# Delta-rule decoder layer on eight cores: diagonal grams by four heads at a time into four quarters of one bank, raw rows a quarter as wide

## The chip, the cores and the metric

One Trainium2 chip, all eight of its cores. Cores 2b and 2b+1 work on sequence b of four: the first has tokens 0 to 255, the second 256 to 511 (its state is built up over the whole sequence, and a flag clears what the first must not see). The metric is the device time of the slowest core in microseconds; the same program runs on every core, and no core waits for another.

## The reference

```python
def step(St, inp):                       # one token, every head: St is 128 x 128
    q_t, k_t, v_t, a_t, b_t = inp
    err = jnp.einsum('bhvk,bhk->bhv', St, k_t) - v_t
    St = a_t[..., None] * St - (b_t[..., None] * err)[..., None] * k_t[:, :, None, :]
    o_t = jnp.einsum('bhvk,bhk->bhv', St, q_t)
    return (St, o_t)
...
q = silu(_dconv_causal(x @ Wq, cqw, cqb)); k = ...; v = ...      # 16 heads of 128, 4 taps
a = jax.nn.sigmoid(x @ Wa + ba); beta = jax.nn.sigmoid(x @ Wb + bb)
o = _delta_rule(q, k, v, a, beta)        # scan over 512 tokens
...
x = x + _L0_attn_ref(_layernorm(x), ...)                 # the delta rule
x = x + _L0_xattn_ref(_layernorm(x), ctx_2048, ...)      # linear attention over 1024 context rows
x = x + _L0_ffn_ref(_layernorm(x), ...)                  # gated MLP, 512 -> 1408 -> 512
```

All in float32. Everything that the change touches lies in the delta rule.

## The kernel before, in words

The delta rule runs over four windows of 128 tokens. A window is four groups of 32 tokens (TS), so there are 16 groups, G = 0 to 15; a group is four chunks of 8 tokens (CH), N = 4G + ck. Windows 0 and 1 only build up state, and work on keys alone ("narrow", `groups_width` 1); in windows 2 and 3 each token has a key and a query side by side ("wide", width 2, so G = 8 to 15). `slab(w)` builds the program in slices: the slab of window w runs its scan, and in the gaps of the scan TensorE makes the projections and convolutions of window w+1 (`project`, in ticks). The slab -1 is the prologue (projection of window 0 alone), slab 3 has the context keys and values of the cross attention in the gaps.

Inside a chunk VectorE solves for the 8 tokens one after the other (`step`, lines 1540 and 1543): it multiplies one row of the chunk's 8 x 8 gram of keys (and queries) by the error and subtracts. Those rows come from `gs`, which holds them spread over all 128 partitions, already multiplied by decays on GpSimd (`decayed_rows`, line 1296). A chunk ends in a `node`: TensorE transposes the updates (910), ScalarE copies them (1170), TensorE multiplies (919), VectorE takes the product off the next chunk (1583, 1595).

The grams reach `gs` by a chain with three DMA legs, once per group, for the group that comes next:

- ScalarE packs the keys of the next group (`pack_keys`, kC), TensorE makes the "diag" tiles (`diagonals`, line 898): for each chunk one matmul of 128 x 128 (16 heads x 8 tokens against the same, two columns each if wide), though only the 16 diagonal 8 x 8 blocks of it are used. Four matmuls of float32, each of which the trace shows as two records. A narrow group fills one PSUM bank of 512 columns, a wide one two banks.
- ScalarE copies each bank to `stage` (1170), SyncE writes `stage` to memory as `raw_rows` (`rows_to_memory`, line 616), 128 rows of 513 or 1026 numbers.
- When that has landed SyncE issues seven or eight small DMAs from memory to memory (`pack_rows`, 629), one for each row t of the 8 x 8 blocks, which pick the diagonal blocks out with a pitch of one row and one block; `packed_rows` is the result.
- When these have landed SyncE loads a chunk's rows to all partitions (`spread_rows`, 642), one chunk per DMA.

The order is written out by hand. A group's program is a list of slots: `("enter",)`, then for each chunk `("step", ck, 0..7)` and `("node", ck)`. Tables say at which slot each engine does a side job: `DIAG_AT`, `ROWS_OUT_AT`, `ROWS_PACKED_AT`, with one entry for groups whose next group lies in the same window (WITHIN) and one for the last group of a window (BORDER). Each engine walks the slots by itself and waits only on semaphores, so on SyncE a slot fixes nothing but the order of its DMAs. At `("step", 2, 7)` of group 11 SyncE also loads the first output weights (`first_wo`, 678: 11 DMAs of 256 KB).

The PSUM tiles of the scan share three banks in rotation (`work`, `Ring`): a tile may be written when the tile three places before it in the list has been emptied.

Of the kernel before, what the change touches and what calls it, by code (L numbers as in the profile page):

```python
# [30 lines left out]
CH = 8  # L31
# [109 lines left out]
for _st in range(NST):  # L141
# [26 lines left out]
                  BORDER: {("step", 2, 6): range(0, 4), ("node", 2): range(4, CH)}}  # L168
# [21 lines left out]
def scan_tiles(G, slot):  # L190
# [16 lines left out]
    if slot == DIAG_AT[rows_of_next(G)] and not last:  # L207
        tiles += [(("diag", G + 1, i), "A") for i in range(groups_width(G + 1))]
# [126 lines left out]
def delta_rule_phase(nc, sh, x, flag, wall, wb, chan, bb, wo, lnwb, ctx_in, w6, wfeat, rows3, cols_in, mask_in):  # L335

    with ExitStack() as ctx:
# [16 lines left out]
        stage = sb("stage", [P, 2 * COLS + 2])  # L354
        raw_rows = nc.dram_tensor("raw_rows", (P, 2 * COLS + 2), F32, kind="Internal").ap()
# [126 lines left out]
        def gram_dst(name):  # L482

            if name[0] == "diag":
                return stage[:, name[2] * COLS:(name[2] + 1) * COLS]
            if name[0] == "gramL8":
                return mL8[:]
            if name[0] == "gram32":
                return mL32[:, 2 * name[2]:].rearrange("p a b -> p (a b)")
            return mL16[:].rearrange("p a b -> p (a b)")  # L490
# [43 lines left out]
        def slab(block, w):  # L534
# [60 lines left out]
            def _(sp):  # L595
# [15 lines left out]
                def rows_to_memory(G, first=0, last=NCK):  # L611

                    sp.wait_ge(work_by["A"], ring.count(("diag", G, groups_width(G) - 1)))
                    qw = groups_width(G)
                    cols = slice(first * P * qw, last * P * qw + qw)
                    sp.dma_start(raw_rows[:, cols], stage[:, cols]).then_inc(rows_out, 16)

                def pack_rows(G, steps, first=0, last=NCK):
# [4 lines left out]
                    for t in steps:  # L623
# [3 lines left out]
                        src = bass.AP(raw_rows.tensor, first * P * qw + t * pitch + t * qw + 1, [[P * qw, last - first], [CH * (pitch + qw), NH], [1, m]])  # L627
# [96 lines left out]
            def _(pe):  # L724
# [161 lines left out]
                def diagonals(name, G):  # L886

                    out = bank(name)
                    if name[2] == 0:
                        pe.wait_ge(keys_packed, G + 1)  # L890
                        if G % NG == 0:

                            pe.wait_ge(heads_ready, heads_by(G // NG))
                            pe.wait_ge(values_ready, heads_by(G // NG))
                    qw = groups_width(G)
                    for i in range(NCK // qw):
                        ck = NCK // qw * name[2] + i
                        last = mm(out[:, i * P * qw:(i + 1) * P * qw], kC[:, ck], view(kbq, of_group(G) * 2 + ck * CH * qw, [TS * qw, NH], [1, CH * qw]),
                                  start=True, stop=True)
# [123 lines left out]
            def _(act):  # L1023
# [112 lines left out]
                def empty(name):  # L1136
# [17 lines left out]
                    elif kind == "diag":  # L1154
# [3 lines left out]
                        dst = stage[:, name[2] * COLS:(name[2] + 1) * COLS]  # L1158
# [945 lines left out]
```

## Time and profile before

| | us |
|---|---|
| median of 3 runs | 1171.84 (1165.03 to 1229.02) |
| the profiled execution, its own time | 1171.2 |
| span of its slowest core, core 7 | 1169.1 |
| spans of the other cores | 1149.3 to 1165.1 |

```profile
PE 911.0 (78%) x5460; PEld 785.0 (67%) x5460; DVE 727.2 (62%) x2247; ACT 303.8 (26%) x778; POOL 549.4 (47%) x887
## 2 busy tenths in 40 slices
PE   2882488997878889767789887649988988578897
DVE  3670578897576786737788898936456656413221
POOL 1242475776455655634656665623757554200000
PEclk9996677886889997778898998758999899679899
```

The engines' rows cut the span into 40 slices of 29 us. The prologue fills the first three, the scan runs to about 1020 us, the token phase (cross attention and MLP) ends it. "PEclk" is the TensorE clock that was granted, in tenths of full speed. PE is TensorE at matmuls, PEld its weight loads, DVE is VectorE, ACT ScalarE, POOL GpSimd, SP SyncE. Dips of PE and DVE together, in slices 4, 18 and 27, are places where both wait.

### The profile page before, as it was taken

How to read it: one execution, taken by the hardware profiler on the slowest of the kernel's cores; microseconds unless marked ns; L12 is line 12 of the kernel's file. 1: busy time of each engine (PE TensorE's matmuls, PEld its weight loads, DVE VectorE, ACT ScalarE, POOL GpSimd, SP SyncE). 2: the span in 40 equal slices, each digit the busy share in tenths (PEclk: the TensorE clock that was granted, in tenths of full speed). 3: DMA queues.
4: the chain of work that ended last, by engine and by line, in shares of the span. 5: the costliest groups of instructions: out<-in, count | busy, mean ns of one | idle time of the engine just before them, and what ended most of it. 6: DMA issues, size and time to landing. Idle time of an engine off the chain costs nothing. (4 is left out here: it accounts for less than half of the span.)

```text
span 1169.1 us, 16180 instructions; the slowest of 8 cores (1149.3 to 1169.1 us)
## 1 busy us (share of the span) xinstructions
PE 911.0 (78%) x5460; PEld 785.0 (67%) x5460; DVE 727.2 (62%) x2247; ACT 303.8 (26%) x778; POOL 549.4 (47%) x887
## 2 busy tenths in 40 slices
PE   2882488997878889767789887649988988578897
PEld 2772477886878788666778776436777877336683
DVE  3670578897576786737788898936456656413221
ACT  1341123232223332213223332202233232103210
POOL 1242475776455655634656665623757554200000
PEclk9996677886889997778898998758999899679899
DMA  5864355663473755546647461375132121419000
GB/s 134 242 189 109 72 105 86 156 133 100 131 161 118 142 165 134 107 99 116 164 129 139 168 151 41 90 225 123 50 66 53 49 61 41 145 32 363 30 1 18
DMA packets 52122, 135.51 MB, mean 116 GB/s; under 512 B 12937, under 2 KB 29769, under 8 KB 46281
## 3 DMA queue, kind: packets, MB, share of 16 engines
q1 hardware_dynamic: 39049, 79.92, 28.7%
q10 hardware_dynamic: 12992, 54.56, 17.1%
q8 instruction: 44, 0.72, 0.3%
q14 instruction: 37, 0.30, 0.1%
HBM read 127.60 MB, written 7.08 MB: 115 GB/s over the span
## 5 line engine op out<-in xcount | busy, mean ns | idle before, releaser
L1540 DVE TENSOR_TENSOR tmp<-gs,ec 128x240 f32<-128x240 f32 (+7 forms) x480 | 121.6, 253 | 90.0 <-POOL gs L1296 76.6
L1296 POOL TENSOR_TENSOR gs<-gs,D 128x560 f32<-128x560 f32 (+1 forms) x64 | 120.7, 1886 | 72.2 <-DMA gs<-packed_rows 72.1
L1543 DVE TENSOR_TENSOR ec<-ec,tmp 128x240 f32<-128x240 f32 (+7 forms) x480 | 128.7, 268 | 16.5
L1340 POOL TENSOR_TENSOR mL<-mL,mask 128x128 f32<-128x128 f32 (+2 forms) x71 | 54.9, 777 | 153.6 <-ACT mL L1170 153.4
L772 PE MATMUL qkvb<-xnT,wt 128*128 128x131 f32 x576 | 96.3, 330 | 16.7 <-DMA wt<-in_wall 8.7
L1221 POOL TENSOR_TENSOR D<-D,A 128x32 f32<-128x32 f32 (+6 forms) x224 | 98.8, 441 | 15.0
L772 PEld LDWEIGHTS qkvb<-xnT,wt 128*128 128x128 f32 x576 | 90.7, 241 | 21.1 <-issue 10.0
L772 PE MATMUL ag<-xnT,wt 128*128 128x128 f32 x672 | 99.9, 300 | 0.0
L772 PEld LDWEIGHTS ag<-xnT,wt 128*128 128x128 f32 x672 | 93.0, 214 | 3.6 <-issue 1.2
L772 PE MATMUL yacc<-xnT,wt 128*128 128x131 f32 x576 | 81.0, 290 | 9.8 <-DMA wt<-in_wall 7.5
L772 PEld LDWEIGHTS yacc<-xnT,wt 128*128 128x128 f32 x576 | 75.1, 202 | 13.2 <-DMA wt<-in_wall 8.1
L1413 DVE SCALAR_TENSOR_TENSOR z<-qkvb,chan_s,z 128x128 f32<-128x128 f32 x240 | 70.6, 344 | 21.2 <-ACT z L1040 18.7
L1496 DVE TENSOR_TENSOR ec<-EO,F 128x128 f32<-128x128 f32 (+1 forms) x64 | 63.8, 997 | 29.1 <-POOL F L1287 21.2
L1348 POOL TENSOR_TENSOR ST<-ST,RR 128x512 f32<-128x512 f32 x56 | 58.9, 1070 | 44.2 <-PE work L856 44.0
L935 PE MATMUL work<-Kn,UT 32*128 32x128 f32 x448 | 73.3, 312 | 3.8 <-DVE ST L1606 2.7
L1230 POOL TENSOR_TENSOR z<-z,sg 128x128 f32<-128x128 f32 x64 | 31.4, 491 | 93.7 <-ACT sg L1063 71.4
L935 PEld LDWEIGHTS work<-Kn,UT 32*128 32x128 f32 x448 | 62.4, 212 | 14.7 <-issue 5.5
L1413 DVE SCALAR_TENSOR_TENSOR z<-yacc,chan_s,z 128x128 f32<-128x128 f32 x240 | 70.6, 344 | 2.3
L1170 ACT ACTIVATE mL<-work 128x128 f32<-128x128 f32 (+2 forms) x71 | 32.1, 454 | 143.0 <-PE work L846 59.0
L870 PEld LDWEIGHTS work<-kbq,Sk 128*128 128x128 f32 x480 | 63.1, 215 | 0.2
L870 PE MATMUL work<-kbq,Sk 128*128 128x64 f32 (+1 forms) x480 | 62.9, 293 | 0.0
L919 PE MATMUL work<-mL,UTs 128*128 128x128 f32 (+1 forms) x128 | 39.3, 418 | 25.7 <-ACT UTs L1170 23.4
(227 smaller groups left out, 1768.0 us busy)
## 6 DMA issues: line engine op xcount, KB each, us to landing
wt<-in_wall ACTq DMA_DIRECT2D x32, 1280.0 KB, 7.8
gs<-packed_rows SPq DMA_DIRECT2D x32, 576.0 KB, 5.8
wt<-in_wall ACTq DMA_DIRECT2D x14, 768.0 KB, 7.0
gs<-packed_rows SPq DMA_DIRECT2D x32, 280.0 KB, 5.5
wt<-in_wall SPq DMA_DIRECT2D x10, 768.0 KB, 7.0
Wgu<-in_wgu SPq DMA_DIRECT2D x2, 2816.0 KB, 24.0
raw_rows<-stage SPq DMA_DIRECT2D x8, 513.0 KB, 7.7
bbc<-beta_rows SPq DMA_DIRECT2D x4, 1024.0 KB, 9.2
```

The source lines that it names most:

```text
L772: last = mm(out, wbufs[h % NBUF][:, k, wgt, :], xnT[:, k, first:], start=(k == 0), stop=(k == KT - 1))
L870: last = mm(out[:, o * qw * TS:(o + 1) * qw * TS], Sk[:, h % 4, h // 4, :], view(kbq, of_group(G) * 2 + h * TS * qw, [1, TS * qw]), start= ...
L919: last = mm(out[:, i * P * QW:(i + 1) * P * QW], UTs[:, i, :], later, start=True, stop=True)
L935: last = mm(out[:, i * DK:(i + 1) * DK], UT32[rows, i, :], Kn[rows, i, :], start=True, stop=True)
L1221: mul = lambda out, x0, x1: chain.link(nc.gpsimd.tensor_tensor(out, x0, x1, ALU.mult))
L1296: nc.gpsimd.tensor_tensor(g, g, view(D, N % 2 * ROWS, [1, n], [0, qw]), ALU.mult).then_inc(dg_ready, 1)
L1340: nc.gpsimd.tensor_tensor(dst, dst, own, ALU.mult).then_inc(masked, 1)
L1348: nc.gpsimd.tensor_tensor(s, s, view(RR, (G % 2 * NH + p0) * (NCK + 1) + NCK, [NCK + 1, n], [0, DK]), ALU.mult).then_inc(state_decayed, 1)
L1413: ins = nc.vector.scalar_tensor_tensor(zj, raw(h, j, tap), chan_s[:, h, j * TAPS + tap:j * TAPS + tap + 1], zj, ALU.mult, ALU.add)
L1496: chain.link(tt(by_row(ec, at, QW * CH), by_row(EO, g % 2 * EO_ROW + ck * CH * QW, TS * QW), from_start(ck), ALU.mult))
L1540: chain.link(tt(tm, view(gs, N % NSLOT * 2 * ROWS + QW * ROW_AT[t], [QW * ROW(t), NH], [1, wd]), view(ec, e0, [QW * CH, NH], [0, wd]), ALU ...
L1543: ins = tt(rest, rest, tm, ALU.subtract)
```

## The change

Four heads at a time (`QUAD`) are multiplied with themselves alone: for each chunk and each of four quads of heads one matmul of 32 x 32 (32 x 64 if wide), whose output goes to partitions 32q to 32q+31 of the bank. All chunks of a group, wide ones too, fit one bank: 128 or 256 columns. So there are 16 matmuls in place of 4, a wide group has one diag tile in place of two, ScalarE copies 128 or 256 columns once in place of 512 once or twice, and `stage` and `raw_rows` have rows of 129 or 258 numbers. The write to memory shifts each quad's 32 rows (a destination of three dimensions, 4 x 32 x columns), so that `pack_rows` finds the blocks with the same pitch as before. In BORDER groups the packing DMAs stand one slot earlier.

```diff
-                  BORDER: {("step", 2, 6): range(0, 4), ("node", 2): range(4, CH)}}
+                  BORDER: {("step", 2, 5): range(0, 4), ("step", 2, 6): range(4, CH)}}
...
-        tiles += [(("diag", G + 1, i), "A") for i in range(groups_width(G + 1))]
+        tiles.append((("diag", G + 1, 0), "A"))
...
-        stage = sb("stage", [P, 2 * COLS + 2])
-        raw_rows = nc.dram_tensor("raw_rows", (P, 2 * COLS + 2), F32, kind="Internal").ap()
+        QUAD = 4
+        stage = sb("stage", [P, 2 * P + 2])
+        raw_rows = nc.dram_tensor("raw_rows", (P + 1, 2 * P + 2), F32, kind="Internal").ap()
...
-                    sp.wait_ge(work_by["A"], ring.count(("diag", G, groups_width(G) - 1)))
+                    sp.wait_ge(work_by["A"], ring.count(("diag", G, 0)))
                     qw = groups_width(G)
-                    cols = slice(first * P * qw, last * P * qw + qw)
-                    sp.dma_start(raw_rows[:, cols], stage[:, cols]).then_inc(rows_out, 16)
+                    cols = slice(first * QUAD * CH * qw, last * QUAD * CH * qw + qw)
+                    pitch = raw_rows.shape[1]
+                    dst = bass.AP(raw_rows.tensor, cols.start, [[QUAD * CH * (pitch + qw), NH // QUAD], [pitch, QUAD * CH], [1, cols.stop - cols.start]])
+                    sp.dma_start(dst, stage[:, cols]).then_inc(rows_out, 16)
...
-                        src = bass.AP(raw_rows.tensor, first * P * qw + t * pitch + t * qw + 1, [[P * qw, last - first], [CH * (pitch + qw), NH], [1, m]])
+                        src = bass.AP(raw_rows.tensor, first * QUAD * CH * qw + t * pitch + t * qw + 1, [[QUAD * CH * qw, last - first], [CH * (pitch + qw), NH], [1, m]])
...
-                    for i in range(NCK // qw):
-                        ck = NCK // qw * name[2] + i
-                        last = mm(out[:, i * P * qw:(i + 1) * P * qw], kC[:, ck], view(kbq, of_group(G) * 2 + ck * CH * qw, [TS * qw, NH], [1, CH * qw]),
-                                  start=True, stop=True)
+                    n = QUAD * CH * qw
+                    for ck in range(NCK):
+                        for q in range(NH // QUAD):
+                            own = slice(q * QUAD * CH, (q + 1) * QUAD * CH)
+                            last = mm(out[own, ck * n:(ck + 1) * n], kC[:, ck, q * QUAD:(q + 1) * QUAD, :],
+                                      view(kbq, of_group(G) * 2 + (q * QUAD * TS + ck * CH) * qw, [TS * qw, QUAD], [1, CH * qw]),
+                                      start=True, stop=True)
...
-                        dst = stage[:, name[2] * COLS:(name[2] + 1) * COLS]
+                        n = NCK * QUAD * CH * qw
+                        dst = stage[:, 0:n]
```

SyncE's DMAs in group 11, the last group of window 2, from the write of the raw rows of group 12 on; before:

```order
L616 DMA raw_rows<-stage 128x1026 [waits work_by_act]
L629 DMA packed_rows<-raw_rows 4x16x16 [waits rows_out]
...
L629 DMA packed_rows<-raw_rows 4x16x10
L678 DMA G<-in_wo 128x512 [waits heads_ready,values_ready,ag_full,og_ready]
...
L678 DMA wo_s<-in_wo 128x512
L629 DMA packed_rows<-raw_rows 4x16x8 [waits rows_out]
...
L629 DMA packed_rows<-raw_rows 4x16x2
L642 DMA gs<-packed_rows 128x1152 [waits ec_final,rows_packed]
L642 DMA gs<-packed_rows 128x1152 [waits ec_final]
```

The same of the changed kernel:

```order
L617 DMA raw_rows<-stage 4x32x258 [waits work_by_act]
L630 DMA packed_rows<-raw_rows 4x16x16 [waits rows_out]
...
L630 DMA packed_rows<-raw_rows 4x16x10
L630 DMA packed_rows<-raw_rows 4x16x8 [waits rows_out]
...
L630 DMA packed_rows<-raw_rows 4x16x2
L679 DMA G<-in_wo 128x512 [waits heads_ready,values_ready,ag_full,og_ready]
...
L679 DMA wo_s<-in_wo 128x512
L643 DMA gs<-packed_rows 128x1152 [waits ec_final,rows_packed]
L643 DMA gs<-packed_rows 128x1152 [waits ec_final]
```

The second half of the packing has moved ahead of the 11 weight loads. It is the one place where SyncE's order changes: in every other group nothing stood between the two halves or behind them before the spread.

TensorE in group 7, where the diag tiles of the first wide group are made, between transposes of the state (L856, in the changed kernel L857); before:

```order
L856 MATMUL work<-ident,ST 128x128 [waits work_by_dve]
L856 MATMUL work<-ident,ST 128x128 x3
L898 MATMUL work<-kbq,kC 128x256 [waits heads_ready,values_ready,keys_packed,work_by_act]
L898 MATMUL work<-kbq,kC 128x256
L898 MATMUL work<-kbq,kC 128x256 [waits work_by_dve]
L898 MATMUL work<-kbq,kC 128x256
L856 MATMUL work<-ident,ST 128x128 [waits work_by_dve,work_by_act]
```

The same of the changed kernel:

```order
L857 MATMUL work<-ident,ST 128x128 [waits work_by_dve]
L857 MATMUL work<-ident,ST 128x128 x3
L900 MATMUL work<-kbq,kC 32x64 [waits heads_ready,values_ready,keys_packed,work_by_act]
L900 MATMUL work<-kbq,kC 32x64 x15
L857 MATMUL work<-ident,ST 128x128 [waits work_by_dve]
```

Four matmuls in two banks, the second bank with a wait of its own, have become 16 in one bank, and the transpose behind them waits for one engine where it waited for two. Nothing else moves on TensorE; VectorE and GpSimd have the same instructions in the same order.

## Rows read from the trace of the kernel before

**Rows 1.** The head of the page: span and instructions.

```profile
span 1169.1 us, 16180 instructions; the slowest of 8 cores (1149.3 to 1169.1 us)
```

**Rows 2.** Waits of the whole span: engine, line, waited for: us, times, longest.

```profile
DVE tmp L1540 <- POOL gs L1296: 76.6, 13, 22.9
POOL gs L1296 <- DMA gs<-packed_rows: 72.1, 6, 22.3
...
DVE tmp L1583 <- PE work L919: 47.5, 17, 9.7
...
PE work L910 <- DVE u L1562: 16.6, 3, 11.1
```

**Rows 3.** Timeline of VectorE, the first steps that waited long: start, length, idle before.

```profile
114.37 0.27 DVE L1540 TENSOR_TENSOR tmp<-gs,ec 128x112 f32<-128x112 f32 x1 [22.90 <-POOL gs L1296]
...
297.72 0.27 DVE L1540 TENSOR_TENSOR tmp<-gs,ec 128x112 f32<-128x112 f32 x1 [5.19 <-POOL gs L1296]
...
518.90 0.40 DVE L1540 TENSOR_TENSOR tmp<-gs,ec 128x240 f32<-128x240 f32 x1 [15.62 <-POOL gs L1296]
...
775.07 0.40 DVE L1540 TENSOR_TENSOR tmp<-gs,ec 128x240 f32<-128x240 f32 x1 [14.95 <-POOL gs L1296]
```

**Rows 4.** Timeline of SyncE's queue, group 7, 486 to 512 us.

```profile
486.51 0.32 SPq L616 DMA_DIRECT2D raw_rows<-stage  x1
...
498.02 4.84 SPq L629 DMA_DIRECT2D packed_rows<-raw_rows  x8
508.48 0.79 SPq L642 DMA_DIRECT2D gs<-packed_rows  x2
```

**Rows 5.** Timeline of SyncE's queue, group 11, 741 to 775 us.

```profile
743.38 0.32 SPq L616 DMA_DIRECT2D raw_rows<-stage  x1
748.81 2.40 SPq L629 DMA_DIRECT2D packed_rows<-raw_rows  x4
751.40 1.29 SPq L678 DMA_DIRECT2D G<-in_wo  x3
...
758.34 2.43 SPq L629 DMA_DIRECT2D packed_rows<-raw_rows  x4
767.19 0.80 SPq L642 DMA_DIRECT2D gs<-packed_rows  x2
```

**Rows 6.** DMA view of 752.3 to 763.2 us: all packets of that stretch.

```profile
DMA packets 1619, 2.80 MB, mean 257 GB/s; under 512 B 253, under 2 KB 253, under 8 KB 1619
```

**Rows 7.** DMA issues on the page: KB each, median us to landing.

```profile
raw_rows<-stage SPq DMA_DIRECT2D x8, 513.0 KB, 7.7
...
raw_rows<-stage SPq DMA_DIRECT2D x7, 256.5 KB, 4.9
```

**Rows 8.** DMA view of 487.2 to 488.5 us, behind the write at 486.51.

```profile
DMA packets 120, 0.49 MB, mean 379 GB/s; under 512 B 0, under 2 KB 0, under 8 KB 120
```

**Rows 9.** DMA view of 93.3 to 96 us, the first raw write alone.

```profile
DMA packets 144, 0.07 MB, mean 24 GB/s; under 512 B 16, under 2 KB 144, under 8 KB 144
```

**Rows 10.** DMA view of 750.0 to 750.7 us, one packing DMA's packets alone.

```profile
DMA packets 68, 0.00 MB, mean 6 GB/s; under 512 B 68, under 2 KB 68, under 8 KB 68
```

**Rows 11.** TensorE by line and shape: records | busy us, mean ns | idle before.

```profile
L898 PE MATMUL work<-kbq,kC 128*128 128x256 f32 x64 | 18.7, 441 | 2.9 <-ACT kC L1177 1.6 <-DVE ST L1606 1.3
...
L898 PE MATMUL work<-kbq,kC 128*128 128x128 f32 x64 | 11.9, 344 | 9.9 <-ACT kC L1177 6.7 <-POOL U L1234 3.2
```

**Rows 12.** Timeline of TensorE: state reads (870) and the diag tiles of group 8.

```profile
154.70 6.87 PE L870 MATMUL work<-kbq,Sk 128*128 128x32 f32 x32
...
482.23 3.62 PE L898 MATMUL work<-kbq,kC 128*128 128x256 f32 x8
...
564.01 3.68 PE L870 MATMUL work<-kbq,Sk 128*128 128x64 f32 x32
```

**Rows 13.** Timeline of ScalarE, group 7: a copy of 256 columns, one of 512.

```profile
478.81 0.39 ACT L1170 ACTIVATE UTs<-work 128x256 f32<-128x256 f32 x1 [0.41 <-PE work L910]
...
485.89 0.60 ACT L1170 ACTIVATE stage<-work 128x512 f32<-128x512 f32 x1 [1.11 <-PE work L898]
```

More of the change, by code:

```diff
@@ L482, in gram_dst @@
         def gram_dst(name):
-            if name[0] == "diag":
-                return stage[:, name[2] * COLS:(name[2] + 1) * COLS]
             if name[0] == "gramL8":
@@ L888, in diagonals @@
                     out = bank(name)
[L889 to L894, printed above, removed]
-                    qw = groups_width(G)
-                    for i in range(NCK // qw):
-                        ck = NCK // qw * name[2] + i
-                        last = mm(out[:, i * P * qw:(i + 1) * P * qw], kC[:, ck], view(kbq, of_group(G) * 2 + ck * CH * qw, [TS * qw, NH], [1, CH * qw]),
-                                  start=True, stop=True)
+                    pe.wait_ge(keys_packed, G + 1)
+                    if G % NG == 0:
+                        pe.wait_ge(heads_ready, heads_by(G // NG))
+                        pe.wait_ge(values_ready, heads_by(G // NG))
+                    qw = groups_width(G)
+                    n = QUAD * CH * qw
[5 more added lines that the diff above has]
+                                      start=True, stop=True)
                     last.then_inc(work_full, 1)
```

## Prediction

> **What bounds the kernel now.** The head of the page gives a span of 1169.1 us [rows 1]. The execution took 1171.2 us, so 2.1 us lie around the span, and it is 0.6 us under the median of the three runs, 1171.84. My sum is made against 1171.2 and read as a median.
>
> I read the waits first. The chain this change works on ends in gs: GpSimd waited 72.1 us for the DMA into gs, in only 6 places, and VectorE waited 76.6 us for GpSimd's product, 13 times [rows 2]. So the chain is hidden almost everywhere. The timeline of VectorE shows where not: the first chunk of the program (22.90 us), and the first chunks of windows 1, 2 and 3 (5.19, 15.62, 14.95) [rows 3]; with the second chunk of the program that is nearly the whole of the 76.6. In other groups a shorter chain buys slack and no time. Hence two questions: what does the change take off the chain at these few borders, and what does it cost on TensorE in all 16 groups, where the cost isn't confined to the borders?
>
> At group 7 SyncE's queue reads: write issued 486.51, packing issued 498.02 to 502.86, spread issued 508.48, VectorE starts 518.90 [rows 3, 4]. At group 11: write 743.38, first half of the packing 748.81, weights from 751.40, second half 758.34, spread 767.19, VectorE 775.07 [rows 3, 5].
>
> **Part 1, the order of the packing at group 11.** The half that moves ahead costs SyncE 2.43 us of issue [rows 5]. After: packing 748.8 to 753.7, the weights 753.7 to about 760.7. Packing took 5.6 us from its last issue to the spread at group 7 (502.86 to 508.48) [rows 4], so its data are there by 759.3, and the spread can be issued at 760.7, which is 6.5 us earlier than 767.19. But its data stand in the same queue behind the weights', which move 2.80 MB in the 10.9 us to 763.2 [rows 6] and now start 2.4 us later; they end at about 765.6. Before, the queue was empty when the spread was issued at 767.19, so its data moved from about 768 on; after, they start behind 765.6. I take **-2.4**, between 0 and -6.5 (if the weights' data drain faster than before). What is queued behind on SyncE is the two spreads and the context's loads; they come earlier too.
>
> **Part 2, the write of raw rows.** A quarter of the bytes looks like a quarter of the time. The landing is 7.7 us for wide, 4.9 us for narrow groups [rows 7], and at group 7 11.5 us (486.51 to 498.02) [rows 4]. But of those 11.5, the data took little: by 488.5 us 0.49 of the 0.53 MB had been moved [rows 8]. The other 9 us are the time until the landing is told, while the 1 MB load behind it and the other cores' loads run. Fewer bytes don't touch that directly. And the new write has an outer dimension of 4. The first write of before, 128 rows, shows 144 packets, 128 of data and 16 that tell the landing [rows 9]. One packing DMA, 4 x 16 pieces, shows 68, which is 64 and 4 [rows 10]. I read this as 16 engines for the one and 4 for the other, so the new write would put 32 rows on each of 4 engines in place of 8 rows on each of 16: as many bytes for each engine as before, and no gain in moving them.
>
> The Trainium skill ("DMA: Bandwidth & Descriptors", section "Why a DMA increments its semaphore by 16 and not by 1") says that the number of engines is the largest up to 16 that divides the slowest dimension of both sides. By that rule 4 and 128 give 4 engines; by bytes alone the write would be done in a quarter of the time.
>
> For the landing at group 7 I take -2 us, because a quarter as many bytes wait to be written: bounds -6.6 (the landing falls to the 4.9 of a narrow write) and +4 (four times as many rows for each engine, each as slow as a wide row now: the 0.49 MB in 1.3 us of [rows 8], times four, is 5.2 against 1.3). At group 11 the write lands in 5.4 us already (743.38 to 748.81) [rows 5], near the 4.9 of a narrow one, and the other two borders have narrow writes; I leave those as they are.
>
> **Part 3, ScalarE's copies.** 512 columns take 0.60 us, 256 take 0.39 [rows 13]. A wide border has one copy in place of the last of two, a narrow one less still: -0.3 for each of the four borders that wait, **-1.2**. A wide group's second bank and its wait go, as does one place in the rotation: the three tiles behind it wait for an older one. I take 0.2 us for each of 8 groups, **-1.5**, between 0 and -4. VectorE's and GpSimd's rows are unchanged.
>
> **Part 4, TensorE.** 4 matmuls of 2 records become 16 of 2. Before, the 8 narrow groups are busy 11.9 us and the 8 wide ones 18.7 [rows 11]. No row shows a matmul with few columns on both sides. The nearest is the state read, also 32 records, of 32 or 64 moving columns but 128 columns of weights: 3.68 us, which with 0.28 us for the last one is 110 ns apart, and 6.87 us where the clock is at its lower level [rows 12]. That is the upper end, 3.7 us for a group. The lower end is a quarter of 110 ns, since the weights are a quarter as wide: 32 x 28 ns and the last one's tail, 1.1 us. I take the middle, 70 ns: 31 x 0.07 + 0.28 = 2.45 us, in 16 groups 39.2, and 1 us more in each of the two or three wide groups at the low clock, where 8 records of 256 columns took 3.62 us [rows 12] and 32 of 64 would take as long. 39.2 + 2 - 30.6 = +10.6 us, nearly all in the narrow groups.
>
> The Trainium skill ("TensorEngine Tiling (Array Packing)", section "Key Properties") says that tiles of the array run independently, but that a change of the tiling mode drains the engine. The first would bring the four quads side by side and lead below my lower end; the second adds to each of the 16 places.
>
> How much of it counts? The node behind the diag tiles made TensorE wait for VectorE 3 times in 16 groups [rows 2]: in the others TensorE came later, so its extra time delays the node. VectorE in its turn waited for the node's product 17 times in 48 [rows 2], so a third of such delays is felt at least. I take half: **+5**, with bounds at half of both ends: (59 - 30.6)/2 = +14 and (17.6 - 30.6)/2 = -6.5.
>
> **Sum.** -2.4 - 2 - 1.2 - 1.5 + 5 = -2.1 us: 1171.2 - 2.1 = **1169**.
>
> **Rivals.**
> *The small matmuls cost as much as whole ones* (slower). 110 ns apart, all of it felt: 59 - 30.6 = +28.4, less the 7.1 us of gains, 1192; with half felt +14 - 7 gives 1178. For it: row 870's pace shows no profit from few moving columns. Against it: weights a quarter as wide. It ends past +2% (23.4 us) only if more than 30.5 us arrive on the path, so beyond the upper end or with drains at each place. Chance 0.15, of which 0.04 past 2%.
> *The write shortens as its bytes do* (faster). Landing at the border of window 2 down by 6.6, 1.5 at each of the other three, the spread of group 11 at its -6.5, quads side by side at -6.5: -6.6 - 4.5 - 6.5 - 2.7 - 6.5 = -26.8, 1144; without the quads 1151. Against it: rows 9 and 10, and data that were moved long before the landing. Chance 0.12, of which 0.03 past -2%.
> *Four engines are a bottleneck* (slower). The write takes 4 us longer in each group, at four borders +16, in the others within the slack: with the rest 1187. For it: [rows 10]. Against it: equal bytes for each engine. Chance 0.06, of which 0.01 past 2%.
> *Nothing moves but the order of group 11*: within 3 us of the forecast, and counted with it.
>
> **How the numbers follow.** Forecast with the last rival 0.67. The range leaves out the outer parts of the others: from 1154 (most of the gains, matmuls at no cost) to 1183 (matmuls dear and half of that felt, a little of the bottleneck). About 2% is what a measurement of this kernel can tell from no change. Faster by more 0.04, slower by more 0.05, within 0.91.
>
> **What would show it.** TensorE's line of 32 x 32 and 32 x 64 matmuls: 512 records; 2.45 us for a group, right if between 1.9 and 3. The write of raw rows: landing 4 to 8 us for wide groups, and 132 packets in a window that holds one alone (128 and 4). The spread for group 12 issued about 6 us earlier behind the write than now, but landing only 2 to 3 us earlier, and VectorE's wait there 12 to 13 us in place of 14.95. The wait at group 8 near 14 us in place of 15.62. VectorE's wait for the node's product (47.5) up by some 5 us. I am wrong if the matmuls' pace is outside 28 to 110 ns, or if the four waits shrink by more than 15 us together.

## The result and the profile after

| | before | after |
|---|---|---|
| time, median of 12 runs each (range) | 1171.06 us (1161.27 to 1229.02) | 1159.65 us (1150.74 to 1164.77) |
| ratio after / before, 95% interval | | 0.9907 (0.9879 to 0.9934) |
| span of the profiled execution; its time | 1169.1; 1171.2 us | 1160.1; 1162.21 us |
| gs chain: VectorE's waits, whole span | 76.6 us, 13 times | 53.6 us, 11 times |

The change takes 11.4 us off, where 2.1 were forecast. 1159.65 lies inside the stated range and within 2% of before. A ratio leaves out executions in which one die ran at a disturbed clock, so on later chips it need not be the quotient of two plain medians; below, ratios are used where there is one.

The head of the page after, its busy line and its line on memory:

```profile
span 1160.1 us, 16932 instructions; the slowest of 8 cores (1139.5 to 1160.1 us)
PE 906.7 (78%) x5844; PEld 781.1 (67%) x5844; DVE 728.5 (63%) x2247; ACT 296.1 (26%) x770; POOL 549.3 (47%) x887
HBM read 127.60 MB, written 2.36 MB: 112 GB/s over the span
```

The page of before had PE busy for 911.0 us and 7.08 MB written.

TensorE by line and shape, for [rows 11], and the timeline of three diag places, for [rows 12]:

```profile
L900 PE MATMUL work<-kbq,kC 128*32 128x64 f32 x256 | 6.1, 245 | 1.6 <-ACT kC L1181 1.6
...
L900 PE MATMUL work<-kbq,kC 128*32 128x32 f32 x256 | 4.3, 215 | 10.6 <-ACT kC L1181 6.9 <-POOL U L1238 3.6
```

```profile
123.99 0.46 PE L900 MATMUL work<-kbq,kC 128*32 128x32 f32 x32 [1.28 <-ACT kC L1181]
...
491.29 1.08 PE L900 MATMUL work<-kbq,kC 128*32 128x64 f32 x32
...
538.12 0.65 PE L900 MATMUL work<-kbq,kC 128*32 128x64 f32 x32 [0.30 <-ACT kC L1181]
```

512 records, as promised, but 10.4 us in all instead of 30.6: a narrow group is done in 0.46 us, a wide one in 0.65, or 1.08 where the clock is at its lower level. At the full clock the starts of the 32 records lie 8.5 ns apart in a narrow group and 14.0 ns in a wide one, in the trace's start times.

The waits of the whole span, for [rows 2], and VectorE's timeline at the four borders, for [rows 3]:

```profile
DVE tmp L1544 <- POOL gs L1300: 53.6, 11, 21.5
POOL gs L1300 <- DMA gs<-packed_rows: 52.7, 6, 20.9
...
DVE tmp L1587 <- PE work L922: 45.1, 16, 9.7
...
PE work L913 <- DVE u L1563: 27.8, 8, 17.2
...
PE work L913 <- DVE u L1566: 19.8, 4, 11.8
```

```profile
112.29 0.27 DVE L1544 TENSOR_TENSOR tmp<-gs,ec 128x112 f32<-128x112 f32 x1 [21.49 <-POOL gs L1300]
...
304.98 0.27 DVE L1544 TENSOR_TENSOR tmp<-gs,ec 128x112 f32<-128x112 f32 x1 [2.69 <-POOL gs L1300]
...
513.93 0.41 DVE L1544 TENSOR_TENSOR tmp<-gs,ec 128x240 f32<-128x240 f32 x1 [2.77 <-POOL gs L1300]
...
763.85 0.41 DVE L1544 TENSOR_TENSOR tmp<-gs,ec 128x240 f32<-128x240 f32 x1 [9.99 <-POOL gs L1300]
```

The four waits fell from 58.66 to 36.94 us on this core, most of it at group 8 (15.62 to 2.77) and group 12 (14.95 to 9.99). VectorE's wait for the node's product fell a little instead of rising. TensorE waited 16.6 us for u in 3 places [rows 2]; in the last row, which is the same wait, it is 19.8 in 4.

SyncE's queue at group 7 and at group 11, for [rows 4] and [rows 5]; the second line shows five of the eight packing DMAs, as the view's window ends there:

```profile
492.85 0.53 SPq L617 DMA_DIRECT2D raw_rows<-stage  x1
...
497.48 3.02 SPq L630 DMA_DIRECT2D packed_rows<-raw_rows  x5
...
506.36 18.75 SPq L643 DMA_DIRECT2D gs<-packed_rows  x3
...
732.77 0.54 SPq L617 DMA_DIRECT2D raw_rows<-stage  x1
737.90 4.82 SPq L630 DMA_DIRECT2D packed_rows<-raw_rows  x8
742.90 1.28 SPq L679 DMA_DIRECT2D G<-in_wo  x3
...
750.79 1.15 SPq L643 DMA_DIRECT2D gs<-packed_rows  x2
```

From write to packing 4.6 us in place of 11.5 at group 7, 5.1 in place of 5.4 at group 11. The first spread for group 12 is issued 18.0 us behind its write (before 23.8), and all eight packing DMAs stand ahead of the weights.

The DMA view of 91.0 to 93.4 us, the first raw write alone, for [rows 9]; the second row is the queue's share:

```profile
DMA packets 133, 0.03 MB, mean 14 GB/s; under 512 B 132, under 2 KB 132, under 8 KB 132
...
q1 hardware_dynamic: 132, 0.02, 4.7%
```

128 packets of data and 4 that tell the landing, where before had 144: the write runs on 4 engines. The semaphore in the trace says the same: after the write at 492.85 it moves 5 times, at 493.67 and then at 497.12, 497.33, 497.44 and 497.46; before, 16 times, from 495.90 to 498.00. The Trainium skill ("DMA: Bandwidth & Descriptors", section "Why a DMA increments its semaphore by 16 and not by 1") says that the issuing sequencer itself adds what the unused engines would, at once, and each used engine adds 1; the trace agrees, with 1 early move and 4 late ones.

### The profile page after: what moved, and what is told of

It is laid out like the page before. It is cut to its first block and busy times, and to the rows that moved or that the text cites. A ratio compares the mean times of both kernels' runs of the same rounds, so it can differ in the third digit from the quotient of the medians.

```text
span 1160.1 us, 16932 instructions; the slowest of 8 cores (1139.5 to 1160.1 us)
## 1 busy us (share of the span) xinstructions
PE 906.7 (78%) x5844; PEld 781.1 (67%) x5844; DVE 728.5 (63%) x2247; ACT 296.1 (26%) x770; POOL 549.3 (47%) x887
## 5 line engine op out<-in xcount | busy, mean ns | idle before, releaser
L1544 DVE TENSOR_TENSOR tmp<-gs,ec 128x240 f32<-128x240 f32 (+7 forms) x480 | 121.6, 253 | 67.3 <-POOL gs L1300 53.6
L773 PE MATMUL ag<-xnT,wt 128*128 128x128 f32 x672 | 95.7, 292 | 0.0
L773 PEld LDWEIGHTS ag<-xnT,wt 128*128 128x128 f32 x672 | 88.3, 205 | 3.5 <-issue 0.9
L773 PE MATMUL yacc<-xnT,wt 128*128 128x131 f32 x576 | 83.6, 296 | 5.0 <-DMA wt<-in_wall 3.6
L871 PEld LDWEIGHTS work<-kbq,Sk 128*128 128x128 f32 x480 | 70.3, 235 | 0.3
L871 PE MATMUL work<-kbq,Sk 128*128 128x64 f32 (+1 forms) x480 | 70.0, 313 | 0.0
L938 PEld LDWEIGHTS work<-Kn,UT 32*128 32x128 f32 x448 | 60.4, 205 | 13.5 <-issue 6.4
```

Of the source, the lines that this page charges most:

```text
L773: last = mm(out, wbufs[h % NBUF][:, k, wgt, :], xnT[:, k, first:], start=(k == 0), stop=(k == KT - 1))
L871: last = mm(out[:, o * qw * TS:(o + 1) * qw * TS], Sk[:, h % 4, h // 4, :], view(kbq, of_group(G) * 2 + h * TS * qw, [1, TS * qw]), start= ...
L938: last = mm(out[:, i * DK:(i + 1) * DK], UT32[rows, i, :], Kn[rows, i, :], start=True, stop=True)
L1544: chain.link(tt(tm, view(gs, N % NSLOT * 2 * ROWS + QW * ROW_AT[t], [QW * ROW(t), NH], [1, wd]), view(ec, e0, [QW * CH, NH], [0, wd]), ALU ...
```

## The experiments

The theories: **T**, the gain is TensorE's, whose diag matmuls cost a third of before; **B**, it is the raw write's, because fewer bytes land sooner; **O**, it is the order at group 11. The expectations call T "theory M" or "theory 1", and set against it a gain made in the chain at the borders ("theory C", "theory 2"), by O, by B or by both. Most edits undo one of these parts. Since single executions differ by several us from core to core, the traces are compared by this table: medians over the eight cores, worked out from the start times of the named operations, in us. "lead" is from the first gs product of the group before to the raw write's issue, "land" from there to the first packing DMA, "pack" to the last one, "to spread" to the next spread's issue, "to product" to the first gs product of the new group. Each entry is a median of its own, so the parts need not add up to the total.

| kernel | group 8: lead, land, total | group 12: lead, land, pack, to spread, to product, total |
|---|---|---|
| before | 28.0, 7.2, 51.7 | 39.7, 4.9, 10.4, 7.0, 5.5, 69.0 |
| changed | 25.4, 4.6, 46.8 | 37.9, 3.9, 4.2, 7.4, 11.5, 66.5 |
| changed, second time | 25.4, 4.2, 45.8 | 37.5, 3.6, 4.2, 7.7, 13.9, 66.6 |
| changed, third time | 25.4, 4.8, 47.1 | 37.9, 3.7, 4.2, 7.8, 11.0, 65.5 |
| order alone | 28.0, 8.0, 52.6 | 39.7, 4.1, 4.3, 7.5, 13.1, 69.0 |
| changed, old order | 26.8, 4.2, 46.8 | 37.6, 3.6, 11.2, 6.9, 5.8, 66.7 |
| write without the quads | 27.8, 4.2, 46.9 | 39.3, 3.6, 4.2, 7.2, 9.8, 65.2 |
| old bytes, 4 engines | 27.5, 11.0, 55.9 | 37.6, 10.4, 4.2, 7.4, 13.5, 74.0 |
| old bytes, 16 engines | 25.4, 4.7, 46.6 | 37.5, 4.3, 4.3, 7.4, 11.6, 66.9 |
| new bytes, 16 engines | 25.4, 3.1, 44.4 | 37.6, 2.9, 4.3, 8.0, 11.4, 65.9 |
| quads in turn | 28.9, 4.6, 49.9 | 38.6, 3.7, 4.2, 7.3, 10.6, 66.0 |
| old matmuls on top | 28.3, 4.4, 50.0 | 40.2, 3.8, 4.2, 7.4, 12.8, 70.0 |
| weights behind the spreads | 25.4, 5.0, 44.1 | 37.6, 3.6, 4.2, 4.6, 6.9, 57.9 |

**The changed kernel again**, on two other chips, as the standard for the runs that shared them.

> The changed kernel itself, beside the three others and the kernel before on this chip, so that each can be set against it. Both theories: ratio 0.9907, between 0.988 and 0.993.

Ratio 0.9965 (0.9888 to 1.0042): above what was expected, with an interval that holds both 0.9907 and no gain at all.

> The changed kernel once more, unedited, as the standard on this chip. So far it stood at 0.9907 [0.9879, 0.9934] and at 0.9965 [0.9888, 1.0042] of the kernel before. Both theories (below) expect 0.990 to 0.995; the wait at group 8 about 3 us, at group 12 8 to 10 us.

Ratio 0.9908 (0.9852 to 0.9964), waits of 8.38 us at group 8, where about 3 were expected, and 10.10 at group 12 on its slowest core. The wait at group 8 is therefore not 2.77 as a rule: over the eight cores its median was 9.35 us before, and 6.1, 4.3 and 5.6 in the three profiles after. The profiled core of before, with 15.62, was the extreme of its eight (5.84 to 15.62).

**The order alone, and the change with the old order.**

```diff
 e1, on the kernel before
-                  BORDER: {("step", 2, 6): range(0, 4), ("node", 2): range(4, CH)}}
+                  BORDER: {("step", 2, 5): range(0, 4), ("step", 2, 6): range(4, CH)}}
 e2, on the changed kernel: the same line back to the old one
```

> The kernel before with one line of the change: the packing DMAs of BORDER groups one slot earlier, ahead of the 11 weight loads in group 11. Theory M (the matmuls): the gain of the whole change, about 11 us, comes from TensorE's diag matmuls; the order alone gives 2 to 3 us, ratio 0.998. Theory C (the chain at the borders): the order is a large part of the gain, VectorE's wait at the first chunk of group 12 falls from 14.95 to about 10 us, ratio 0.995 to 0.996.

> The changed kernel with the packing DMAs of BORDER groups back at their old slots. Theory M: it keeps nearly all of the gain, ratio to the kernel before 0.992 to 0.993, with VectorE's wait at group 12 back at about 15 us. Theory C: it loses about half, ratio 0.995 to 0.996.

Ratios 1.0048 (0.9962 to 1.0133) and 0.9978 (0.9921 to 1.0036), both level with before within their intervals. Neither theory's figures came: with the order alone no time was gained and the wait at group 12 stayed (median of eight cores 14.80 us, before 14.55), and with the old order that wait was 9.9 us and not 15, while the ratio lies above both forecasts, 0.992 to 0.996. The timeline of SyncE's queue with the order alone:

```profile
745.46 0.32 SPq L616 DMA_DIRECT2D raw_rows<-stage  x1
...
749.57 4.83 SPq L629 DMA_DIRECT2D packed_rows<-raw_rows  x8
754.58 1.30 SPq L678 DMA_DIRECT2D G<-in_wo  x3
...
762.42 0.88 SPq L642 DMA_DIRECT2D gs<-packed_rows  x2
```

The spread leaves 17.0 us behind the write instead of 23.8, yet the table gives group 12 the same total, 69.0: packing is 6.1 us shorter and "to product" 7.6 longer (5.5 to 13.1). The spread's data wait behind the weights'. The loads' last landing, again as the median of eight cores, comes 21.0 us behind the raw write before and 26.5 us behind it with the order alone, and the first gs product at 29.2 and 29.3. With the old order in the changed kernel the total is 66.7 against 66.5, with 11.2 and 5.8 us for packing and "to product" in place of 4.2 and 11.5. The profiled execution with the order alone was a long one, 1190.45 us, but its two cores whose end was not stretched (see below) have 67.0 and 69.3 us for group 12, and those of before 65.7 to 71.6. So in the traces the order is worth nothing, and O falls there. The times leave it less sure: 0.9978 lies 0.71 points above the 0.9907 of the changed kernel, plus or minus 0.64, but that was measured on another chip, and the changed kernel was not measured on this one.

**The weights behind both spreads.** If that reading is right, the weights should stand last.

```diff
-                    if w == NWIN - 2 and g_last(G) and slot == ("step", 2, 7):
+                    if w == NWIN - 2 and g_last(G) and slot == ("node", 3):
                         first_wo()
```

> The changed kernel with the 11 weight loads of group 11 issued behind both spreads of group 12, at the slot of node 3. Both theories: the spread's data no longer stand behind 2.8 MB. VectorE's wait at group 12 falls from 10 us to between 2 and 4 us, landing of the spread about 5 us after its issue; ratio to the kernel before 0.984 to 0.987, unless the weights then come too late for the output projection in group 12, which would show as a wait of TensorE for in_wo.

> The changed kernel with the 11 loads of the output's weights behind both spreads of group 12 in SyncE's queue, as once before, now with more rounds. The wait at group 12 was 1.26 us there against 9.99. If that wait is on the path of the slowest core, the time is 6 to 9 us (0.5% to 0.8%) under the changed kernel and the ratio 0.983 to 0.988; if the weights then come late for the tail or another core sets the end, it is within 2 us of the changed kernel.

The first time there was no ratio; the median was 1167.8 us of 7 runs, with before at 1185.28, and the wait at group 12 was 0.6 to 2.2 us on its cores, less than the 2 to 4 expected. The second time it was 0.9859 (0.9758 to 0.9960), from 2 runs. SyncE's queue and VectorE's wait:

```profile
734.17 4.81 SPq L630 DMA_DIRECT2D packed_rows<-raw_rows  x8
744.52 2.88 SPq L643 DMA_DIRECT2D gs<-packed_rows  x2
747.58 1.28 SPq L679 DMA_DIRECT2D G<-in_wo  x3
...
753.51 0.40 DVE L1544 TENSOR_TENSOR tmp<-gs,ec 128x240 f32<-128x240 f32 x1 [1.56 <-POOL gs L1300]
```

"To product" is back at 6.9 us and the total at 57.9, 7.6 under the changed kernel on that chip; the eight-core median of the wait is 1.1 us against 8.9. The end does not suffer: from the last group's first product to the end it is 207.8 us against 207.6. Against the changed kernel the ratio differs by 0.49 points, plus or minus 1.15 (the two half widths, squared, added, and the root taken; so for all differences here). The wait is all but gone in both profiles; that the time follows is likely, not settled. It has the lowest ratio of this study.

**The bytes and the engines.** Three kernels vary what the write carries and on how many engines.

```diff
 e5, e8: four DMAs of 32 rows, so 16 engines each (e6: not this)
...
-                    sp.dma_start(dst, stage[:, cols]).then_inc(rows_out, 16)
+                    for q in range(NH // QUAD):
+                        dst = bass.AP(raw_rows.tensor, q * QUAD * CH * (pitch + qw) + cols.start, [[pitch, QUAD * CH], [1, cols.stop - cols.start]])
+                        sp.dma_start(dst, stage[q * QUAD * CH:(q + 1) * QUAD * CH, cols]).then_inc(rows_out, 16)
...
 e6, e8: the old row length
...
-        stage = sb("stage", [P, 2 * P + 2])
+        stage = sb("stage", [P, 2 * COLS + 2])
...
-                    cols = slice(first * QUAD * CH * qw, last * QUAD * CH * qw + qw)
+                    cols = slice(first * QUAD * CH * qw, COLS * qw + qw if last == NCK else last * QUAD * CH * qw + qw)
```

> The changed kernel with the raw write as four DMAs of 32 rows each, one for each quad, whose outer dimension is 32, so by my reading 16 engines take part in each. If four engines limit the changed kernel's write, its landing is 1 to 3 us shorter here and the time falls by up to 4 us at the borders. If not, SyncE's three further issues (about 1.2 us) cost 0 to 4 us. In an undisturbed window the packets show 16 that tell a landing for each DMA, 64 in all, against 4.

> The changed kernel with rows of 513 and 1026 numbers written again (their further columns are zeros or leftovers that nobody reads), in the one DMA of 4 x 32 rows. If the quarter of the bytes is what shortened the wait at group 8 (15.62 to 2.77 us), the landing is 11 us or more here, and that wait comes back, +4 to +12 us; four times the bytes on four engines adds at least 4 us to each wide write, which other groups hide. If bytes don't matter: 0 to +3 us.

> The changed kernel with the old bytes written (rows of 513 and 1026 numbers; the added columns of stage are zeros or old data, which nobody reads), but as four DMAs of 32 rows, so that the engines carry as much each as before the change. The run with the old bytes in one DMA of 4 x 32 rows had the wait at group 8 back at 11.2 us and a landing of 10.6 us. Theory 1, the bytes set the landing: as that run, wait at group 8 8 to 16 us, landing 9 to 12 us, time 1.0% to 1.7% over the changed kernel. Theory 2, what cost the time there was four times the bytes on each of few engines: the landing returns to 4 to 6 us, the wait at group 8 to about 3 us, the time to within 0.4% of the changed kernel.

Ratios 0.9889 (0.9748 to 1.0029), 1.0073 (1.0001 to 1.0144), 0.9937 (0.9871 to 1.0004). The semaphore of a write in four DMAs moves 64 times, 16 for each, so the reading of 16 engines holds. SyncE's queue at group 7 with the old bytes on 4 engines, and VectorE's waits at groups 8, 9 and 12:

```profile
480.86 0.55 SPq L617 DMA_DIRECT2D raw_rows<-stage  x1
491.43 4.82 SPq L630 DMA_DIRECT2D packed_rows<-raw_rows  x8
...
510.71 0.40 DVE L1544 TENSOR_TENSOR tmp<-gs,ec 128x240 f32<-128x240 f32 x1 [11.22 <-POOL gs L1300]
576.14 0.40 DVE L1544 TENSOR_TENSOR tmp<-gs,ec 128x240 f32<-128x240 f32 x1 [6.45 <-POOL gs L1300]
...
775.94 0.40 DVE L1544 TENSOR_TENSOR tmp<-gs,ec 128x240 f32<-128x240 f32 x1 [19.06 <-POOL gs L1300]
```

and with the old bytes on 16:

```profile
488.02 1.71 SPq L618 DMA_DIRECT2D raw_rows<-stage  x4
492.85 4.84 SPq L631 DMA_DIRECT2D packed_rows<-raw_rows  x8
```

The issue-to-landing time of the wide groups' writes, averaged over the eight wide groups' eight-core medians, is 6.8 us before, 6.0 with the old bytes on 16 engines, 4.3 with the new ones on 16, 4.7 with the new ones on 4, and 11.4 with the old ones on 4. So both matter and neither alone: rows of 4104 bytes cost 5 us of landing more on 4 engines than on 16, rows of 1032 bytes 0.4 us on average. At the two borders of the table it is more, 1.1 to 1.9 us at group 8 (3.1 against 4.2 to 5.0) and 0.7 to 1.0 at group 12 (2.9 against 3.6 to 3.9); in the time that doesn't show (0.76 points under the changed kernel beside it, plus or minus 1.6). That the old bytes bring the long landing back held for e6 (landing 10.6, ratio 1.08 points over the changed kernel beside it, plus or minus 1.05), but e8 took the side of its rival: 4.8 us and 0.29 points over the changed kernel, plus or minus 0.87. In the traces B falls as the source of the gain: with every byte of before written, on 16 engines, the groups' totals are those of the changed kernel (46.6 and 66.9). The times agree but don't exclude it, as the whole gain, 0.92 points, lies within that interval.

**The write without the quads.**

```diff
-                        for q in range(NH // QUAD):
-                            own = slice(q * QUAD * CH, (q + 1) * QUAD * CH)
-                            last = mm(out[own, ck * n:(ck + 1) * n], kC[:, ck, q * QUAD:(q + 1) * QUAD, :],
...
+                        at = ck * P * qw % COLS
+                        last = mm(out[:, at:at + P * qw], kC[:, ck], view(kbq, of_group(G) * 2 + ck * CH * qw, [TS * qw, NH], [1, CH * qw]),
+                                  start=True, stop=True)
```

> The changed kernel with the old four whole matmuls of 128 x 128 in each group in place of the 16 quads (they go to one bank, the wide group's last two over its first two, and the copy takes the first columns: the diagonal blocks of the quads' quarters are not computed here, so the output is not the reference's). So this is the smaller write, the shorter copy and the new order without the cheaper matmuls. Theory 1 (matmul time on TensorE is felt nearly in full): the 20 us of TensorE come back, time 1.2% to 1.7% over the changed kernel, that is level with or above the kernel before (1.002 to 1.008), although the wait at group 8 stays near 3 us. Theory 2 (the gain is the write's, matmuls are felt at a third): 3 to 8 us over the changed kernel, ratio 0.993 to 0.999, wait at group 8 near 3 us.

Ratio 1.0068 (1.0003 to 1.0132): 1.60 points over the changed kernel beside it, plus or minus 0.86, or 19 us, plus or minus 10. TensorE's two lines:

```profile
L899 PE MATMUL work<-kbq,kC 128*128 128x256 f32 x64 | 19.5, 460 | 0.5 <-ACT kC L1179 0.5
L899 PE MATMUL work<-kbq,kC 128*128 128x128 f32 x64 | 12.1, 349 | 10.5 <-ACT kC L1179 6.8 <-POOL U L1236 3.7
```

31.6 us again, 21.2 more than with quads. T's expectation is met in the time. But its trace doesn't say how: up to the last group it is as fast as the changed kernel. The borders take 46.9 and 65.2 us (in the table), and from the first gs product of the program to that of group 15 it takes 827.8 us (median of eight cores) against 829.9, 835.4 and 831.4 in the three profiles of the changed kernel and 835.0 before. What differs lies behind. One row for core 4 and one for core 3, each from the last group's first product to its end; the columns are us, then busy time of PE, PEld, DVE, ACT, POOL with records, the granted clock as a share of full speed, and the DMA share and rate:

```profile
944.00:1166.80 222.80, 181.50 (x732) 131.06 (x732) 70.81 (x187) 33.14 (x95) 30.98 (x37) 0.81 0.25 84
```

```profile
942.00:1151.20 209.20, 167.40 (x732) 123.23 (x732) 70.83 (x187) 33.12 (x95) 30.91 (x37) 0.87 0.24 88
```

The same 732 matmuls take 14 us longer at a mean clock of 0.81 than at 0.87. Four of this run's eight cores had an end of 222 us or more, and six of eight with the order alone; none in the profiles of before and of the changed kernel, in three executions of the latter. There are no diag matmuls in that stretch, and kernels with the quads had long ends too: four of eight cores with the old bytes on 4 engines (218 to 223 us), two of eight with the old order, with 16 engines and with the quads in turn. So the long end is not tied to the old matmuls, and one profile of each kernel can't say how often each has it.

**The quads in turn, and the old matmuls on top.** The first lets all chunks of one quad run before the next quad, so that neighbours share a place in the array. The second makes the old four matmuls first and the quads behind them, into the same bank.

```diff
 e7
-                    for ck in range(NCK):
-                        for q in range(NH // QUAD):
+                    for q in range(NH // QUAD):
+                        for ck in range(NCK):
 e3
+                    for ck in range(NCK):
+                        at = ck * P * qw % COLS
+                        mm(out[:, at:at + P * qw], kC[:, ck], view(kbq, of_group(G) * 2 + ck * CH * qw, [TS * qw, NH], [1, CH * qw]),
+                           start=True, stop=True)
```

> The changed kernel with the two loops of the diag matmuls exchanged: the four chunks of one quad of partitions one after the other, then the next quad. If the 8 to 14 ns between records come from four quads running side by side, the group takes 1.0 to 3.7 us here in place of 0.46 (narrow) and 0.65 (wide), and the program 0 to +20 us more. If a narrow matmul is just as quick by itself, the pace stays, and so does the time.

> The changed kernel that makes the old diag matmuls of 128 x 128 into the same bank ahead of the 16 new ones, which overwrite them, so TensorE has its old 30.6 us of diag matmuls and the new 10.4 us besides. Everything behind TensorE is as in the changed kernel. Theory M: half to all of 30.6 us comes back, +15 to +30 us against the changed kernel, ratio to the kernel before 1.004 to 1.017. Theory C: TensorE's time there is hidden, ratio 0.99 to 0.995.

In turn, TensorE's lines are

```profile
L900 PE MATMUL work<-kbq,kC 128*32 128x64 f32 x256 | 13.2, 247 | 1.4 <-ACT kC L1181 1.3
...
L900 PE MATMUL work<-kbq,kC 128*32 128x32 f32 x256 | 9.0, 222 | 6.5 <-POOL U L1238 3.4 <-ACT kC L1181 3.0
```

22.2 us in place of 10.4, with the same 512 records. A narrow group takes 1.33 us where the clock is low, 0.87 where it is high, a little under the 1.0 to 3.7 expected. Ratio 1.0006 (0.9915 to 1.0096), 0.41 points over the changed kernel beside it, plus or minus 1.2: the direction expected, not resolved. With the old matmuls on top the median is 1205.54 us of 6 runs, with before at 1185.28 and no ratio: dearer by some 20 us than before, with 42.1 us of diag work in its trace in place of 30.6. The direction is the expected one and the medians are 1.7% apart, the upper end of the forecast; with no ratio it proves little.

## Why the prediction was right and where it was wrong

The time stayed within 2% of before and inside the range, as forecast; three of the four terms failed in sign or size. Nor did the range hold because the sum was good: 1159.65 is nearer to its lower end, 1154, which was made of matmuls at no cost and most of the gains, than to the forecast of 1169. Both signs of being wrong that the prediction gave have come: the matmuls' pace is outside 28 to 110 ns, and the four waits shrank by 21.7 us together, not by 15 at most.

**Part 4, TensorE (+5) failed in sign.** The step was the pace: "the middle, 70 ns" between 110 and 28. Measured: 8 to 14 ns, 0.46 to 1.08 us for a group in place of 2.45, 10.4 us in all where 41.2 were forecast. The upper end came from the state read, with weights of 128 columns. Two factors lie between. Weights of 32 columns, in turn: 22.2 us of the 30.6. Neighbouring records in different quarters of the array: 10.4. My lower end held only the first factor. The prediction named the second, gave its rule, and left it outside the bounds. The Trainium skill ("TensorEngine Tiling (Array Packing)", section "Key Properties") says that tiles "operate independently"; 10.4 against 22.2 us for the same 512 records agrees. By the same section of the Trainium skill a change of the tiling mode drains the engine; no idle time shows it here: ahead of the diag places TensorE sat idle for 1.6 and 10.6 us, against 2.9 and 9.9 in [rows 11], and behind each of the 16 places for nothing, before and after. Undoing the quads costs 19 us, plus or minus 10, in the timed runs, so the term has the other sign; which part of it was felt, the half that the prediction took or another, no run shows.

**Part 2, the write (-2): its reading right, its size wrong where it was counted.** The engines are 4. The landing at group 7 fell on the profiled core by 6.9 us, past my bound of -6.6, because I read 11.5 us from one core; over eight cores it is 7.2 to 4.6, 2.6 us. What I did not see was the lead: the write is issued 2.6 and 1.8 us earlier within groups 7 and 11 (28.0 to 25.4, 39.7 to 37.9). At group 12 every kernel of the table with the quads side by side has 37.5 to 37.9, the quads in turn 38.6 and every one with the old matmuls 39.3 or more, so this part is TensorE's; at group 8 it is less clear (25.4 to 27.5 against 27.8 to 28.3, but 28.9 in turn). "I leave those as they are" for the other borders was wrong too: the waits at all of them fell. The wait at group 8 was to be near 14 us; it is 2.77 on the profiled core and 6.1 in the middle of the eight (before 9.35).

**Part 1, the order (-2.4) failed.** The issue moved as said (18.0 us behind the write, forecast about 6 earlier, measured 5.8) but the landing not at all: 69.0 and 69.0. I had the right mechanism, data behind the weights' data. The step that failed is "they end at about 765.6": I let the weights' data end 2.4 us later, and with the order alone they end 5.5 us later behind the write (26.5 against 21.0), which leaves nothing of the 2.4. The wait at group 12 went to 9.99, where 12 to 13 was written; the lead and the landing are shorter, and the order has no share in it that shows.

**Part 3, copies (-1.2) held in size:** ScalarE's copy into stage takes up to 0.39 us for 256 columns and 0.27 for 128 in the changed kernel's trace, where [rows 13] has 0.60 for 512. The rotation's -1.5 was not measured by itself; copies, single bank and rotation together shorten the lead by 0.2 us at group 8 and 0.4 at group 12 (28.0 and 39.7 before, 27.8 and 39.3 for the write without the quads).

**The rivals.** The small matmuls as dear as whole ones: out, at 0.46 to 1.08 us a group. Four engines as a bottleneck: out for these bytes as a cost over before, since the landing fell; true for four times as many (1.0073). The write shortens as its bytes do, with the quads side by side, 1144: of its parts the quads came, the landing's 6.6 us came on the profiled core alone (2.6 in the middle of the eight) and the 6.5 us of the spread at group 11 did not come.

**Where the rest of the gain went.** Take the medians of the eight cores, before against after: the first product comes 3.4 us earlier (113.8 to 110.4), the way from there to the first product of group 15 is 5.1 us shorter (835.0 to 829.9), the rest 0.3. Within that way the stretches up to groups 4, 8 and 12 are 0.9, 4.9 and 2.5 us shorter (45.0 to 44.1, and the table's totals), 8.3 together, so the groups between lost some 3 us. None of this needs the quads: without them the first product is at 110.7 (with the order alone at 113.3) and the borders take 46.9 and 65.2 us. And the quads with the old bytes on 16 engines have 46.6 and 66.9. So either of the two, the quads or the smaller write, can be undone without making the borders longer.

The 20.2 us taken from TensorE inside the groups show nowhere in a profile. TensorE's busy time on the page fell only from 911.0 to 906.7, so the other matmuls took 16 us longer, at a mean granted clock of 0.848 against 0.855 on the slowest core and 0.849 against 0.861 over the eight. From the first product to that of group 15 the means over the eight cores are 671 us busy at a clock of 0.855 before, 674 at 0.838 and 678 at 0.832 in the first and third profile of the changed kernel, and 676 at 0.848 for the write without the quads. In the timed runs that the ratios use it is the same way round: 0.847 against 0.858 on the chip of the third measurement, 0.838 against 0.852 on the other. So part of what is saved in waits and matmuls goes with a lower clock.

What lowers it was not shown. Shorter waits alone don't explain it: the kernel with the old bytes on 4 engines waited longest and had the lowest clock of all that have a ratio (0.825), and the one with the weights behind the spreads waited least and had 0.854, above the changed kernel beside it. The write without the quads had 0.844, with a ratio above 1 although its waits at the borders were shorter than before; on the slowest core of each of these runs the mean was 0.831 against 0.842 with the changed kernel. If all of TensorE's 907 us went with the clock, that alone would be 12 of the 19 us, an estimate from these three numbers. That the quads bring the gain is therefore shown by the timed runs alone, and how their 19 us divide between their own time and the clock stays open.

## What to carry to other kernels

Grams of which only diagonal blocks are needed can be made as column quarters, with neighbouring instructions in different quarters: the inner loop's order alone was 10.4 against 22.2 us of TensorE's time. When a DMA gets a new outer dimension, count its engines and its bytes per engine together; 4 engines in place of 16 cost 0.4 us of landing on average for rows of 1 KB and 5 us for rows of 4 KB. Moving an issue ahead in a queue gained nothing here, since a larger transfer still stood between it and its data; moving the large one back took 7.6 us off that border. And read a border wait on all cores before pricing it: one core showed 15.62 us where the median was 9.35. Busy time taken from TensorE is not time gained: here 20.2 us less of diag matmuls left its total 4.3 us lower, at a lower granted clock.

## What was not expected of the hardware

- Matmuls of 32 weight columns and 32 or 64 moving columns, f32, two records each, follow each other at 8 to 14 ns at the full clock when consecutive ones sit in different quarters, whereas the state read's records, 128 columns wide, are 110 ns apart [rows 12].
- A write's data can all be under way long before it is told: before, at group 7, the last of 128 data packets started at 488.86 and the semaphore moved between 495.90 and 498.00; after, the last started at 496.47 and the semaphore was complete at 497.46.
- The end of the program takes about 208 us on a core or 218 to 228 for the same 732 matmuls, as the clock is granted, in neighbouring cores together. One profile can mislead by 14 us and more.
